# Attention scores and row maxima as 32-row products on three strips, with the stages of the loop reordered

### What does this kernel compute?

```python
q, k, v = jnp.split(x @ W_attn + b_attn, 3, axis=-1)          # x: (32, 324, 192) after layernorm
att = jnp.einsum('bhqd,bhkd->bhqk', q, k) * (1.0 / np.sqrt(hd))
keep = (j <= i) & (j > i - 64)
att = jnp.where(keep[None, None], att, -jnp.inf)
att = jax.nn.softmax(att, axis=-1)
y = jnp.einsum('bhqk,bhkd->bhqd', att, v)                      # then y @ W_proj + b_proj
```

### What does the change do?

Queries lie in 96 rows as three strips of 32, two heads each. Each strip's queries are held twice, each time with one of its two heads set to zero, so that a product over 32 rows gives the scores of both heads side by side. The three strips write three banks, one each. A unit of maxima and a step of scores now cover two blocks and fill all three banks; there are three of each per image. The negated maximum is no longer a row of the float32 queries but row 118 of the mask product, in 16 bit. The exponential takes three banks at once. Patch tokens of both halves go to one bank of their own and are cut into pieces with the back's steps between; values, maxima and projections out are interleaved; on VectorE the order follows, routing comes later, and the sum of squares is three additions instead of a reduction.

```diff
             def maxima(i, u, back):
...
+                for r in range(RG):
+                    if u > 0:
+                        pe.wait_ge(d_max, UNITS * i + RG * (u - 1) + r + 1)
+                    mm(ST[0:2 * QB, r, 0:4 * KW], identb[0:2 * QB, 0:2 * QB],
+                       mqb[:, 2 * min(u, 1):2 * min(u, 1) + 2, :].unsqueeze(2).broadcast_to([2 * QB, 2, 2, KW]),
+                       start=True, stop=True, skip_group_check=True)
+                for m in range(4):
+                    t, g = 2 * u + m // 2, m % 2
+                    for r in range(RG):
+                        last = mm(ST[0:2 * QB, r, KW * m:KW * m + KW],
+                                  QDb[32 * r:32 * r + 32, g, t, :, :].rearrange("p s q -> p (s q)"),
+                                  KTb[32 * r:32 * r + 32, g, QB * t:QB * t + KW],
+                                  start=False, stop=True, skip_group_check=True)
+                        if m == 3:
+                            last.then_inc(p_smax, 1)
...
+            def scores(a, j):
...
+                else:
+                    pe.wait_ge(a_exp, 3 * a + j)
+                for r in range(RG):
+                    mm(ST[0:KW, r, 0:8 * QB], identx[:, :],
+                       MM[:, j:NBLK:PAIRS, 4 * r:4 * r + 4, :].rearrange("p t h q -> p t (h q)"),
+                       start=True, stop=True, skip_group_check=True)
+                for s in range(2):
+                    t = j + PAIRS * s
+                    for g in range(2):
+                        for r in range(RG):
+                            place = 2 * QB * (2 * s + g)
+                            last = mm(ST[0:KW, r, place:place + 2 * QB], KT[32 * r:32 * r + 32, g, QB * t:QB * t + KW],
+                                      QD[32 * r:32 * r + 32, :, g, QB * t:QB * t + QB],
+                                      start=False, stop=True, skip_group_check=True)
                 last.then_inc(p_st, 1)
...
             def body(i, front, back, route):
...
+                if front:
+                    tokens(i, 0, range(0, 2))
+                if back:
                     max_turn(b)
+                if front:
+                    tokens(i, 0, range(2, PCH))
+                    tokens(i, 1, range(0, 4))
                 if back:
                     scores(b, 0)
+                if front:
+                    tokens(i, 1, range(4, PCH))
+                    patch_squares(i)
                 if back:
                     scores(b, 1)
+                    weighted(b, 0)
                     scores(b, 2)
+                    weighted(b, 1)
...
+                    y_turn(b, 0)
                 if front:
                     x_turn(i, back)
...
+                if back:
                     weighted(b, 2)
                 if front:
+                    project_qk(i, back)
...
+                    y_turn(b, 1)
                 if front:
+                    project_v(i, 0)
+                if route:
...
+                    prefixes(c)
                 if front:
+                    maxima(i, 0, back)
+                    project_v(i, 1)
+                if back:
...
+                    y_turn(b, 2)
+                if front:
+                    maxima(i, 1, back)
+                    project_v(i, 2)
+                if back:
+                    project_out(b, 0, front, route)
+                if front:
+                    maxima(i, 2, back)
+                if back:
+                    project_out(b, 1, front, route)
+                    project_out(b, 2, front, route)
```

More of the change, by code:

```diff
@@ L43 @@
 QB = 54
+PLACE = 200
 NBLK = T // QB
@@ L49 @@
 ORDER = [0, 3, 1, 4, 2, 5]
-UNITS = HG * NBLK // 4
+RG = HG // 2
+PAIRS = NBLK // 2
+GROUPS = 2 * RG
+UNITS = PAIRS * RG
 PATCH_DIM = 16 * 16 * 15
@@ L74 @@
 M_MT = M_MQ + 3 * KW
-MASKS = M_MT + 3 * QB
+M_IX = M_MT + 3 * QB
+MASKS = M_IX + KW
 def cut(ap):
@@ L290, in build, with banks @@
         HTL = sb("HTL", [128, FCH, 128])
-        ST = ctx.enter_context(nc.psum_tensor("ST", [128, 4, 512], F32))
-        Y = ctx.enter_context(nc.psum_tensor("Y", [128, 512], F32))
-        G = ctx.enter_context(nc.psum_tensor("G", [128, 3, 512], F32))
+        bank_turn = ExitStack()
+        def banks(name, shape):
+            return bank_turn.enter_context(nc.psum_tensor(name, shape, F32))
+        ST = banks("ST", [128, RG, 512])
+        G = banks("G", [128, 4, 512])
+        Y = banks("Y", [128, 512])
+        bank_turn.close()
+        HX = ctx.enter_context(nc.psum_tensor("HX", [128, 4, 512], F32))
+        TX2 = ctx.enter_context(nc.psum_tensor("TX2", [128, 3, 512], F32))
+        YX = ctx.enter_context(nc.psum_tensor("YX", [128, 512], F32))
         PD = nc.dram_tensor("probabilities", [EXPERTS, 128, TILES], F32, kind="Internal").ap()
@@ L480, in front @@
                 sp.wait_ge(d_mt, i + 1)
-                for par in range(2):
-                    sp.dma_start(QD[HC:HC + 1, HG * par:HG * par + HG, :],
-                                 mT[:, QB * par:QB * par + QB]).then_inc(s_mrow, 16)
+                sp.dma_start(MM[KW:KW + 1, :, :, :].rearrange("o t h q -> o (t h q)").rearrange(
+                    "o (m q) -> o m q", q=2 * QB), mT[:, :]).then_inc(s_mrow, 16)
                 if more:
@@ L553, in _ @@
             gp.wait_ge(g_we, 3)
-            nc.gpsimd.memset(QD[:, :, :], 0.0).then_inc(g_set, 1)
-            gp.wait_ge(g_set, 7)
-            nc.gpsimd.memset(KT[HC:HC + 1, :, :], 1.0).then_inc(g_set, 1)
+            nc.gpsimd.memset(QD[:, :, :, :], 0.0).then_inc(g_set, 1)
             nc.gpsimd.memset(YT[HC:HC + 1, :, :], 1.0).then_inc(g_set, 1)
-            gp.wait_ge(g_set, 9)
+            gp.wait_ge(g_set, 8)
+            for t in range(NBLK):
+                at_mask = M_MT + QB * min(t, 2)
+                nc.gpsimd.tensor_copy(MM[:, t, :, :], masks[0:KW + 1, at_mask:at_mask + QB].unsqueeze(1).broadcast_to(
+                    [KW + 1, 2 * HG, QB])).then_inc(g_set, 1)
+            gp.wait_ge(g_set, SETS)
             def hold():
@@ L677, in image_high, with exps, y_turned @@
                 copy(cut(imgH[:, :, 0:NPATCH]), img[:, :, :]).then_inc(a_ih, 1)
-            def exps(a, n):
-                act.wait_ge(p_st, 6 * a + n + 1)
-                if n >= 4:
+            def exps(a, j):
+                act.wait_ge(p_st, 3 * a + j + 1)
+                if j == 2:
                     act.wait_ge(p_pv, 3 * a + 1)
-                elif n < 2 and not (isinstance(a, int) and a == 0):
+                elif j == 0 and not (isinstance(a, int) and a == 0):
                     act.wait_ge(p_pv, 3 * a)
-                nc.scalar.activation(PR[:, n % 4, :, :], ST[0:KW, 2 * (n % 2):2 * (n % 2) + 2, 0:HG * QB],
-                                     ACT.Exp).then_inc(a_exp, 1)
-            def y_turned(a, j, bank):
+                nc.scalar.activation(PR[:, j % 2, :, :, :, :, :].rearrange("p m o g s q -> p m (o g s q)"),
+                                     ST[0:KW, :, 0:8 * QB], ACT.Exp).then_inc(a_exp, 1)
+            def y_turned(a, j):
                 act.wait_ge(p_yt, 3 * a + j + 1)
@@ L693, in y_turned @@
                     last = copy(YT[0:HC, c, :].rearrange("p (s j q) -> p s j q", s=2, j=3)[:, :, j, :],
-                                G[0:HC, bank, 128 * c:128 * c + 128].rearrange("p (s q) -> p s q", s=2)[:, :, 0:QB])
+                                G[0:HC, 0, 128 * c:128 * c + 128].rearrange("p (s q) -> p s q", s=2)[:, :, 0:QB])
                 last.then_inc(a_yt, 1)
@@ L711, in queries_keys @@
                     act.wait_ge(p_qkv, 6 * i + g + 1)
-                    bank = 2 - g
+                    bank = 3 * g
                     act.mul(QS[:, g, :], G[0:HC, bank, 0:T], HD ** -0.5)
@@ L717, in queries_keys, with values @@
                     if g == 0 and not first:
-                        act.wait_ge(p_st, 6 * i)
+                        act.wait_ge(p_st, 3 * i)
                         act.wait_ge(p_smax, UNITS * i)
[L720 to L724, removed]
+                    copy(KT[0:HC, g, PAD:PAD + T], G[0:HC, 1 + g, 0:T])
+                    copy(KTb[:, g, PAD:PAD + T], G[0:HC, 1 + g, 0:T]).then_inc(a_qk, 1)
+            def values(i, n):
+                m0, m1 = ((0, 2), (2, 3))[n]
+                if n == 0 and not (isinstance(i, int) and i == 0):
                     act.wait_ge(s_v, 64 * i)
                     act.wait_ge(d_rx, i)
[L728 to L731, removed]
+                act.wait_ge(p_qkv, 6 * i + n + 5)
+                copy(VT[:, m0:m1, :], G[0:VTOK, (3, 1)[n], 0:(m1 - m0) * VDX].rearrange("p (m d) -> p m d", d=VDX)).then_inc(
+                    a_v, 1)
             def residual(i, back):
@@ L758, in body @@
                 if back:
-                    exps(b, 4)
-                if route:
-                    router_exp(c)
+                    exps(b, 2)
+                    y_turned(b, 0)
                 if front:
                     x_turned(i)
-                if back:
-                    exps(b, 5)
-                if front:
```

(147 more changed lines are left out.)

196 lines of the change are left out of this document (78 added, 118 removed).

### What did one profiled run look like?

The page is one execution under the profiler, slowest core; times in us unless marked ns, Lnnn a source line. Parts: engine busy times, 40 slices in busy tenths (PEclk is TensorE's granted clock), DMA queues, the critical chain, the costliest instruction groups (busy, mean ns, idle before and its releaser), DMA issues.

```text
span 1632.3 us, 45807 instructions
## 1 busy us (share of the span) xinstructions
PE 1456.6 (89%) x14287; PEld 1287.7 (79%) x14288; DVE 1110.6 (68%) x3571; ACT 614.2 (38%) x1274; POOL 614.3 (38%) x1130
## 2 busy tenths in 40 slices
PE   5699999999999999999999999840069999999997
PEld 4588888887888888888788888730059999999996
DVE  5556666666666666666666666558858888888886
ACT  1244334434433533443443353214024444434442
POOL 5122332422333232233233324126525555555554
PEclk9799999999999999999999999965569999999999
DMA  6122332222222132222223222137001111111111
GB/s 160 41 67 50 70 75 53 63 68 67 56 72 71 50 69 67 62 60 68 71 53 71 74 50 65 45 98 209 0 11 46 42 41 45 44 41 38 44 42 29
DMA packets 116677, 99.98 MB, mean 61 GB/s; under 512 B 58313, under 2 KB 103444, under 8 KB 116651
## 3 DMA queue, kind: packets, MB, share of 16 engines
q1 hardware_dynamic: 107820, 83.23, 21.0%
q0 software_dynamic: 8832, 16.45, 3.3%
HBM read 52.96 MB, written 18.44 MB: 44 GB/s over the span
## 4 chain that ended last, share of the span: by engine, by line
PE 62%; DMA 10%; issue 8%; DVE 6%; SPq 6%; ACT 6%; ACTq 0%; DVEq 0%; POOL 0%; POOLq 0%
PE ST L1140 12%; DMA img<-in_x 10%; PE G L911 8%; PE Y L1163 6%; PE ST L939 4%; PE G L876 4%; PE G L923 4%; PE Y L979 4%; PE G L1151 4%; PE Y L1169 4%; PE ST L943 3%; PE ST L965 3%; SPq L482 2%; PE G L852 2%; ACT imgH L677 2%
## 5 line engine op out<-in xcount | busy, mean ns | idle before, releaser
L965 PE MATMUL ST<-arena,KT 97*117 97x324 f32 x768 | 271.4, 439 | 0.0
L685 ACT ACTIVATE PR<-ST 117x648 f32<-117x648 f32 x192 | 136.0, 709 | 233.9 <-PE ST L965 233.9
L562 POOL TENSOR_TENSOR gpause<-neghalf 128x1 f32<-128x1 f32 x120 | 23.1, 193 | 399.6 <-DVE TK L1425 305.2
L1333 DVE TENSOR_REDUCE M<-ST 108x4 f32<-108x468 f32 x288 | 162.0, 637 | 2.0 <-PE ST L943 0.6
L979 PEld LDWEIGHTS Y<-V,PR 117*54 117x54 f32 x4608 | 123.0, 130 | 42.7 <-ACT PR L685 22.2
L965 PEld LDWEIGHTS ST<-arena,KT 97*117 97x117 f32 x768 | 127.2, 183 | 36.6 <-issue 1.3
L876 PE MATMUL G<-WEH,imgH 121*108 121x194 f32 x512 | 139.4, 272 | 0.3 <-DVE WP L1277 0.3
L979 PE MATMUL Y<-V,PR 117*54 117x17 f32 x4608 | 132.4, 203 | 6.5 <-ACT PR L685 5.6
L876 PE MATMUL G<-WEH,imgL 121*108 121x194 f32 x512 | 133.1, 260 | 0.0
L876 PE MATMUL G<-WEL,imgH 121*108 121x194 f32 x512 | 133.0, 260 | 0.0
L833 ACT CAST HTH<-G 128x384 fp32r<-128x384 f32 x176 | 75.7, 481 | 132.8 <-PE G L1151 132.8
(11 more groups left out here) (249 smaller groups left out, 3629.8 us busy)
## 6 DMA issues: line engine op xcount, KB each, us to landing
img<-in_x SPq DMA_DIRECT2D x32, 741.1 KB
scratch<-dispatched SPq DMA_DIRECT2D x92, 102.0 KB, 1.9
V<-VT SPq DMA_DIRECT2D x32, 258.2 KB
arena<-QS SPq DMA_DIRECT2D x192, 40.5 KB, 2.0
W<-in_w SPq DMA_DIRECT2D x4, 1152.0 KB
W<-in_w SPq DMA_DIRECT2D x8, 576.0 KB, 10.1
V<-VT SPq DMA_DIRECT2D x32, 129.1 KB
QDb<-QSb SPq DMA_DIRECT2D x192, 20.2 KB
```

What stands on the lines that cost most here:

```text
L685: nc.scalar.activation(PR[:, n % 4, :, :], ST[0:KW, 2 * (n % 2):2 * (n % 2) + 2, 0:HG * QB], ACT.Exp).then_inc(a_exp, 1)
L965: last = mm(ST[0:KW, bank, 0:HG * QB], KT[:, g, QB * t:QB * t + KW], QD[:, g:HEADS:2, QB * t:QB * t + QB], start=False, stop=True)
L1333: v.tensor_reduce(M[:, 4 * n:4 * n + 4], ST[0:2 * QB, n % 4, 0:4 * KW].rearrange("p (h k) -> p h k", h=4), AX_X, ALU.max, negate=True).the ...
```

### How long did it take before?

| | |
|---|---|
| median of three | 1632.58 us |
| profiled execution, and its span | 1634.14 us, 1632.3 us |
| TensorE products busy | 1456.6 us, 89% |
| weight loads | 1287.7 us, 79% |
| VectorE | 1110.6 us, 68% |
| ScalarE | 614.2 us, 38% |
| GpSimd | 614.3 us, 38% |
| mean granted TensorE clock | 0.946 |

### What happened to the run time?

New time over old: 1.2574, so slower.

The changed kernel takes 2051.32 us (2047.09 to 2060.49) against 1632.69 us: 1.2574 times as long, interval 1.253 to 1.2619. The profiled execution spans 2045.3 us.

What follows compares the result with a forecast made beforehand. TensorE's own work was taken to bound the attention loop. Savings of 3.2 us an image, about 100 us, less new waits of about 45 us, gave net about 55 us: 1577 us expected, between 1505 and 1640.

Steps and rivals of the forecast that it cites:

- TensorE's own work sets the time of the attention loop: Attention loop, 500 to 900 us: TensorE busy 394.88 of 400 us, so work taken from it counts 32 times.
- The condition that no new wait takes its place: Attention loop: TensorE work removed shortens the kernel only as long as no new wait replaces it.
- The saving of 2.7 us an image on the score products: Score products in the attention loop: three strips may run at once, 3.8 us an image after the change, 2.7 us saved.
- The saving of 0.5 us on the maxima: Maxima in the attention loop: their 36 products take 1.4 us an image instead of 1.9 us.
- New waits "at 1.5 us an image": Attention loop: waits for exponential and reductions, with the front's statistics before the turn of x, about 45 us in all.
- The strongest other side: Attention loop: strips do not overlap, only tails saved, new waits stay, about 1675 us; slower given 0.21 overall.

### Why was the prediction wrong?

It forecast 1577 us, faster; the kernel takes 2051 us, 419 us longer. The main cause is TensorE's clock: two new waits in each image, 4.6 us together, drop it to 1.2 GHz, and it stays there for 13.5 to 17 us at each. In the loop the granted clock fell from 1.00 to 0.66, and with both waits taken out of TensorE's timeline (ScalarE's square moved, and other products run over the wait for the queries) it was 0.95 and the time 1699 us.

- "TensorE's own work sets the time of the attention loop": right of the kernel before, which waited for 5 us in 400 us. The condition that no new wait takes its place did not hold.
- The saving of 2.7 us an image on the score products: right, a little small. Twelve products and three masks take 1.67 us at the full clock, 5.0 us an image against 8.3 us. The strips do run side by side: made with 96 rows instead, the same twelve products take 2.54 us and not 1.01 us.
- The saving of 0.5 us on the maxima: there in the products (three dozen at 0.34 us, 1.0 us against 1.9 us), but given back, since the masks of the second and third unit wait for VectorE's reductions: three masks that take 0.64 us without a wait take 1.35 and 0.87 us, read at full clock with both new waits taken out, some 0.9 us an image. This is a wait that the forecast did reckon with (1.9 us of reductions less 1.0 to 1.4 us of other products, twice), and about at its size.
- New waits "at 1.5 us an image", for the exponential and the reductions: the first wrong step. Beside those 0.9 us, 4.8 us were measured: 2.3 us for the queries' DMA, whose six issues take 3.9 us and whose maxima were moved up close behind them, 2.3 us for the exponential, which ScalarE starts late because the square of the next image stands ahead of it and waits for that image's DMA, and 0.2 us more. The forecast looked at the sizes of the exponential and of the reductions, and not at the queue of DMA issues or at the order on ScalarE; both were in the trace of the kernel before, where the same six issues took 3.97 us, the first 6.0 us ahead of the maxima and so just in time, and the square waited 2.28 us for its image ahead of an exponential.
- The step that cost most is one that the sum did not have: it priced a wait at its own length. An image went from 31.5 to 45.1 us; with 4.8 us of waits and 3.3 us saved on the scores, about 12 us of that are left for the lower clock, two and a half times the waits themselves (an estimate that takes everything else at nothing; the clock's 0.34 of 45.1 us, 15 us, is its upper bound). A wait of 1.9 us put into the kernel before, with nothing else changed, cost 130 us in all, 4.1 us an image; 3.5 to 7 us at the lower clock came with nine of eleven such waits.
- The strongest other side named was that the strips would not overlap, at 1675 us. They do; the loss came from elsewhere.

What keeps the clock low for so long is shown in part. Behind the wait for the queries it is the 32-row products: after a wait of 3.15 us, with the clock at full for 20 us ahead of it, 15 us at the lower clock followed in the changed kernel with ScalarE's square moved, and 4 us after a wait of 3.10 us at the same place in the changed kernel with its scores and maxima made over 96 rows. That run with 96 rows, though its products take 5.4 us more an image, took 1843 us, also because its wait for the exponential shrank to 0.7 us. Behind the wait for the exponential the cause of the length stays open: 32-row products stand only in the first 2.7 us of those 14 us, and elsewhere 9 us at the lower clock followed a wait of 3.11 us with no 32-row product among the work. Length of the wait has a part too: in the kernel before, 3.2 us instead of 1.9 us gave stretches of 6.5 to 10.5 us. How the chip weighs rows, columns and pauses is not settled by these runs. Nor was the change tried with both waits gone and nothing put in their place; with the 2.6 us of filling products an image that run still lost 66 us to the kernel before, and what it would be without them stays an open sum.

### What carries over to other kernels?

Before a stage of a kernel bound by TensorE is made shorter or moved, trace each of its inputs back through the DMA queue and the in-order engine that makes it, and put the time that is left beside the new filling: here 5.5 us of DMA had one turn and a third of the values before it. Price a wait on TensorE with the stretch at half clock that follows it, read from the granted clock in the trace, and not with its own length. Small-row products that run side by side do save time at full clock (1.01 us for 2.54 us here), but behind a wait they can keep the clock low for longer (15 us for 4 us here), so look for waits ahead of them first.

### What did the runs show of the hardware that was not expected?

- TensorE stayed at the lower level (0.52) for 14 us in which it was busy for 13.98 us, with 32-row products in the first 2.7 us alone: being busy in the profile did not bring the clock back.
- Short waits were enough at times. In the kernel before, the one wait of 0.76 us was followed by a dip of 3 us. In the changed kernel with the wait for the queries filled and the square moved, six of the waits for the exponential, 0.72 to 1.10 us long, were followed by 3 to 7 us at the lower clock, and one more of 0.72 us and all shorter ones by none.
- More work was faster: 5.4 us more of products an image at full clock (three times 1.53 us for the scores and three times 0.28 us for the maxima), with the order unchanged, took 208 us off the whole, as the clock was higher (0.94 for 0.66 in the loop) and one wait shorter.
